# First attention: dense transposed probabilities, attending on 64x32 parts of the array, a v tile between attending and scores, two sets of split x chunks

## The diff under test

- `probT` loses its zero blocks: it is [2, 8, 128] instead of [2, 16, 128]. Nothing is zeroed ahead of the first turn, and the copy out of PSUM takes two copies of 128 x 512 for each t instead of four of 64 x 512.
- The probabilities are laid out as (head group, head, sentence, key), so a transpose of 128 columns holds one head for both sentences. The scores put heads in the rows and sentences in the columns; `beta` becomes one column for each sentence, and scaling and masking takes four instructions of 128 x 512 instead of two of 128 x 1024.
- attend(i) contracts over 64 rows (one sentence) with 64 columns: 64 matmuls of 64x32 weights instead of 32 of 128x32. The two sentences go to two PSUM banks.
- values(i+1) is cut: its tile t=0 is ahead of attend(i), its tile t=1 behind it, ahead of scores(i+1).
- The split x chunks have two sets of tiles, so splitting chunk i+2 waits for the values of chunk i only.

```diff
             def attend(c):
...
                     pe.wait_ge(pt_copied, 2 * c + t + 1)
-                    for h in range(NH0):
-                        e, r = h // 4, h // 2 % 2
-                        mm = nc.tensor.matmul(PS[32 * (h % 4):32 * (h % 4) + 32, o_bank(c) + t, e * P:(e + 1) * P],
-                                              v_sb[:, c % 2, t, h * HD0:(h + 1) * HD0], probT[:, t, 8 * r + 2 * e + h % 2, :],
-                                              start=True, stop=True, skip_group_check=True)
-                    mm.then_inc(pv_done, 1)
+                    for e in range(KD):
+                        for j in range(2):
+                            rows = slice(64 * j, 64 * j + 64)
+                            for hh in range(4):
+                                h = 4 * e + hh
+                                at_col = e * P + t * S
+                                mm = nc.tensor.matmul(PS[32 * hh:32 * hh + 32, o_bank(c) + j, at_col:at_col + S],
+                                                      v_sb[rows, c % 2, t, h * HD0:(h + 1) * HD0],
+                                                      probT[rows, t, 4 * (hh // 2) + 2 * (e // 2) + hh % 2, (e % 2) * S:(e % 2 + 1) * S],
+                                                      start=True, stop=True, skip_group_check=True)
+                mm.then_inc(pv_done, 1)
...
             def turn(i):
...
                 prob_transposes(i, 1)
-                values(i + 1)
+                values(i + 1, 0)
                 attend(i)
+                values(i + 1, 1)
...
             def scores(c):
...
-                            mm = nc.tensor.matmul(PS[64 * j:64 * j + 64, 2 * r + e // 2, at_col:at_col + P],
-                                                  qT[rows, e, b * S:(b + 1) * S], kbd[rows, e, b, :], start=True,
-                                                  stop=True, skip_group_check=True)
+                                out = PS[64 * a:64 * a + 64, 2 * r + half, :].rearrange("p (h c) -> p h c", h=2)
+                                mm = nc.tensor.matmul(out[:, :, b * S:(b + 1) * S],
+                                                      qT[rows, e, b * S:(b + 1) * S], kbd[rows, e, b, :], start=True,
+                                                      stop=True, skip_group_check=True)
...
             def split_x(c):
-                act.wait_ge(v_done, 2 * c)
+                if c >= 2:
+                    act.wait_ge(v_done, 2 * c - 2)
                 act.wait_ge(x_in, 16 * c)
-                nc.scalar.copy(xs[0][:, :, :], xr[:, :, :]).then_inc(x_hi, 1)
+                nc.scalar.copy(xs_of(c)[0][:, :, :], xr[:, :, :]).then_inc(x_hi, 1)
...
             def copy_prob(c, t):
-                if c == 0:
-                    act.wait_ge(zeroed, 1)
-                    act.wait_ge(zeroed_low, 1)
                 act.wait_ge(pt_done, 2 * c + t + 1)
-                for h in range(2):
-                    for j in range(2):
-                        src = PS[64 * h:64 * h + 64, 2 * t:2 * t + 2, :].rearrange("p a (m j q) -> p (a m) j q", j=2, q=S)
-                        dst = probT[64 * j:64 * j + 64, t, :, j * S:(j + 1) * S].rearrange("p (m h) q -> p m h q", h=2)
-                        ins = nc.scalar.copy(dst[:, :, h, :], src[:, :, j, :])
+                for n in range(2):
+                    ins = nc.scalar.copy(probT[:, t, 4 * n:4 * n + 4, :].rearrange("p a b -> p (a b)"),
+                                         PS[:, 2 * t + n, :])
                 ins.then_inc(pt_copied, 1)
...
-            nc.vector.memset(probT[:, 0, :, :], 0.0).then_inc(zeroed_low, 1)
...
             def scale_and_mask(i):
...
                 for t in range(NP_):
-                    out = prob[:, t, :, :].rearrange("p (g h) k -> p g (h k)", h=2)
-                    src = PS[:, 0:KD, :].rearrange("p a (e c) -> p (a e) c", e=2)[:, :, t * P:(t + 1) * P]
-                    m2 = mask[:, :].unsqueeze(1).to_broadcast([P, NH0 // 2, 2 * S])
-                    nc.vector.scalar_tensor_tensor(out, src, beta[:, 2 * i + t:2 * i + t + 1], m2,
-                                                   ALU.mult, ALU.add).then_inc(soft, 1)
+                    for j in range(2):
+                        b = 2 * t + j
+                        ins = nc.vector.scalar_tensor_tensor(prob[:, t, :, :, j, :].rearrange("p g h k -> p (g h) k"),
+                                                             scores_of[:, :, b * S:(b + 1) * S],
+                                                             beta[:, BC * i + b:BC * i + b + 1], m8, ALU.mult, ALU.add)
+                    ins.then_inc(soft, 1)
...
             def split_out(c):
-                for t in range(NP_):
-                    act.wait_ge(pv_done, 2 * c + t + 1)
-                    nc.scalar.copy(oT[0][:, :, t * P:(t + 1) * P],
-                                   PS[:, o_bank(c) + t, :].rearrange("p (e q) -> p e q", e=KD)).then_inc(ot_hi, 1)
+                act.wait_ge(pv_done, c + 1)
+                for j in range(2):
+                    whole, high, _ = out_part(c, j)
+                    nc.scalar.copy(high, whole).then_inc(ot_hi, 1)
```

More of the change, by code:

```diff
@@ L79, in adaln_ffn_kernel @@
         mask = at("mask", 512, [2 * S], F32)
-        beta = at("beta", 1536, [B // 2], F32)
+        beta = at("beta", 1024, [B], F32)
         lut_sb = at("lut_sb", 1600, [LUTN], F32)
@@ L114, in adaln_ffn_kernel @@
         w_raw = [at(f"w_raw{n}", w_at, [KD, D], F32) for n, w_at in enumerate((K1 + 4 * SLOT, K1 + SLOT, o, K3 + 139264))]
-        prob = at("prob", o, [NP_, NH0, S], F32); o += 8192
-        probT = at("probT", o, [NP_, NH0, P], F32); o += 16384
+        prob = at("prob", o, [NP_, KD, 2, 2, S], F32); o += 8192
+        probT = at("probT", o, [NP_, NH0 // 2, P], F32)
+        xs_odd = [at(f"xs_odd{i}", o + 8192 + 4096 * i, [KD, CA], F32R) for i in range(2)]; o += 16384
         oT = [at(f"oT{i}", o + 4096 * i, [KD, CA], F32R) for i in range(2)]; o += 8192
@@ L271, in adaln_ffn_kernel @@
         ident_made = sem("ident_made")
-        zeroed = sem("zeroed")
-        zeroed_low = sem("zeroed_low")
+        ones_made = sem("ones_made")
         beta_ready = sem("beta_ready")
@@ L437, in adaln_ffn_kernel, with rows_of, xs_of @@
             assert step_unit[s + 1] == TREE * (b + 1) and s + 3 <= group_step[g] + b - GROUPS[g][0], b
+        def rows_of(t):
+            return prob[:, t, :, :, :, :].rearrange("p g h j k -> p (g h j) k")
+        def xs_of(c):
+            return xs_odd if c % 2 else xs
         def even(c):
@@ L639, in _ @@
                                     base=0, pattern=[[-1, P]], channel_multiplier=1).then_inc(ident_made, 1)
-            nc.gpsimd.memset(probT[:, 1, :, :], 0.0).then_inc(zeroed, 1)
-            nc.gpsimd.memset(onesr[:, :], 1.0).then_inc(zeroed, 1)
+            nc.gpsimd.memset(onesr[:, :], 1.0).then_inc(ones_made, 1)
             for sb in range(NSB):
@@ L666, in _, with project @@
         def _(pe):
-            def project(w, bank0, done):
+            def project(c, w, bank0, done):
                 for e in range(KD):
@@ L673, in project @@
                         for a, b in PASSES:
-                            mm = nc.tensor.matmul(out, w_sb[w][a][:, k, e * P:(e + 1) * P], xs[b][:, k, :],
+                            mm = nc.tensor.matmul(out, w_sb[w][a][:, k, e * P:(e + 1) * P], xs_of(c)[b][:, k, :],
                                                   start=(n == 0), stop=(n == 3 * KD - 1))
@@ L715, in keys @@
                     pe.wait_ge(v_copied, 2 * c)
-                project(1, k_bank(c), k_done)
+                project(c, 1, k_bank(c), k_done)
             def queries(c):
@@ L721, in queries, with values @@
                     pe.wait_ge(ot_lo, 2 * c - 2)
-                project(0, q_bank(c), q_done)
-            def values(c):
-                if c == NCA - 1:
+                project(c, 0, q_bank(c), q_done)
+            def values(c, t):
+                if t == 0 and c == NCA - 1:
                     pe.wait_ge(y_copied, 2 * c - 2)
-                elif c:
+                elif t == 0 and c:
                     pe.wait_ge(q_copied, 2 * c + 2)
-                for t in range(NP_):
[L731 to L739, removed]
+                n = 0
+                for k in range(KD):
+                    if c == 0 and t == 0 and k % 2 == 0:
+                        part_ready(KD + 2 + k // 2)
+                    for a, b in PASSES:
+                        mm = nc.tensor.matmul(PS[:, v_bank(c) + t, :], xs_of(c)[a][:, k, t * P:(t + 1) * P],
+                                              w_sb[2][b][:, k, :], start=(n == 0), stop=(n == 3 * KD - 1))
+                        n += 1
+                mm.then_inc(v_done, 1)
             def scores(c):
@@ L743, in scores @@
                 pe.wait_ge(k_copied, 2 * c + 2)
-                for e in range(KD):
+                for half in range(KD // 2):
                     for b in range(BC):
[L746 to L749, removed]
```

(72 more changed lines are left out.)

## What the kernel has to compute

```python
# x is (32, 64, 512): 32 sentences of 64 tokens; 16 heads of 32
def proj(x, W):
    y = jnp.einsum('bsd,ed->bse', x, W)
    return y.reshape(b, s, NHEAD, HEAD_DIM).transpose(0, 2, 1, 3)
q, k, v = proj(x, Wq), proj(x, Wk), proj(x, Wv)
beta = jnp.minimum(attention_precision, 4.0)[:, None]     # one number for each sentence
scores = jnp.einsum('bhqd,bhkd->bhqk', q * beta, k) / np.sqrt(HEAD_DIM)
scores = jnp.where(causal, scores, jnp.finfo(scores.dtype).min)
attn = jax.nn.softmax(scores, axis=-1)
out = jnp.einsum('bhqk,bhkd->bhqd', attn, v)
y = jnp.einsum('bsd,ed->bse', out.transpose(0, 2, 1, 3).reshape(b, s, D_MODEL), Wo)
# then: x + FFN whose weights come from a table of 16 values, then a second layer
```

## The kernel as it stood

| | us |
|---|---|
| the profiled execution's own time | 877.43 |
| span of its profile | 875.6 |
| TensorE matmul busy in the span | 851.2 (97%) |
| VectorE busy | 668.6 (76%) |
| ScalarE busy | 377.6 (43%) |

### One profiled run, no edit

One profiled execution on the slowest core, in us unless ns is written; L12 is line 12 of the kernel. 1 busy time (PEld: TensorE's weight loads), 2 busy tenths in 40 slices (PEclk: granted clock), 3 DMA queues, 4 the chain that ended last, 5 costly groups with the idle time before them and its releaser, 6 DMA issues.

```text
span 875.6 us, 13669 instructions
## 1 busy us (share of the span) xinstructions
PE 851.2 (97%) x5384; PEld 714.8 (82%) x5384; DVE 668.6 (76%) x825; ACT 377.6 (43%) x829; POOL 8.7 (1%) x14
## 2 busy tenths in 40 slices
PE   7999999999999999999999999999999999997997
PEld 7899999999887888888888888888887445887996
DVE  5798887988899999989998883435454677877764
ACT  6776887678652312222121211221222012776652
POOL 1000000000000000000000000000001000000000
PEclk9999999999999999999999999999999999998999
DMA  8102111210616101011011001004637433621000
GB/s 280 43 26 67 44 48 44 68 36 13 230 50 227 36 0 37 1 36 36 0 37 32 24 0 61 1 0 179 252 115 270 161 130 144 287 97 49 1 0 24
DMA packets 26163, 69.79 MB, mean 80 GB/s; under 512 B 3201, under 2 KB 11777, under 8 KB 24065
## 3 DMA queue, kind: packets, MB, share of 16 engines
q1 hardware_dynamic: 25632, 67.53, 21.5%
q0 software_dynamic: 480, 1.57, 0.5%
HBM read 55.98 MB, written 13.11 MB: 79 GB/s over the span
## 4 chain that ended last, share of the span: by engine, by line
PE 82%; DVE 9%; ACT 6%; DMA 2%; issue 1%; POOL 0%; SPq 0%; DVEq 0%; ACTq 0%
PE PS L837 26%; PE PS L894 13%; PE PS L1033 7%; PE PS L1141 5%; PE PS L974 4%; PE PS L736 4%; PE PS L674 4%; ACT prob L1233 4%; PE PS L1153 2%; PE PS L1078 2%; PE PS L785 2%; PE PS L689 2%; PE PS L750 1%; PE PS L775 1%; PE PS L952 1%
## 5 line engine op out<-in xcount | busy, mean ns | idle before, releaser
L837 PE MATMUL PS<-ys,wtabA 128*128 (+1 forms) x576 | 135.2, 390 | 1.4 <-DVE hf L1752 0.8
L837 PEld LDWEIGHTS PS<-ys,wtabA 128*128 128x128 f32 x576 | 107.7, 188 | 24.3 <-issue 2.1
L1309 ACT ACTIVATE sg<-PS 128x512 f32<-128x512 f32 x42 | 25.1, 599 | 195.0 <-PE PS L837 195.0
L837 PE MATMUL PS<-ys,wtabB 128*128 (+1 forms) x384 | 89.7, 389 | 0.0
L837 PEld LDWEIGHTS PS<-ys,wtabB 128*128 128x128 f32 x384 | 72.1, 188 | 15.0
L674 PE MATMUL PS<-xs,w_sb 128*128 128x256 f32 x672 | 82.3, 284 | 0.3 <-DVE xs L1657 0.3
L674 PEld LDWEIGHTS PS<-xs,w_sb 128*128 128x128 f32 x672 | 80.9, 192 | 1.6 <-issue 1.6
L1233 ACT ACTIVATE prob<-prob,negmax 128x64 f32<-128x64 f32 x256 | 62.9, 337 | 8.7 <-DVE negmax L1693 8.7
L894 PE MATMUL PS<-hs,wtabA 128*128 128x512 f32 x272 | 66.5, 389 | 0.0
L1752 DVE TENSOR_TENSOR hf<-sg,PS 128x512 f32<-128x512 f32 x42 | 28.9, 688 | 45.3 <-ACT sg L1309 22.0
L894 PEld LDWEIGHTS PS<-hs,wtabA 128*128 128x128 f32 x272 | 51.1, 188 | 10.6
(11 more groups left out here) (229 smaller groups left out, 1449.9 us busy)
## 6 DMA issues: line engine op xcount, KB each, us to landing
idx_raw<-in_idx SPq DMA_DIRECT2D x22, 384.0 KB, 3.1
y_dram<-yc SPq DMA_DIRECT2D x8, 512.0 KB, 3.7
y_raw<-y_dram SPq DMA_DIRECT2D x4, 1024.0 KB, 9.4
h_dram<-h_tile SPq DMA_DIRECT2D x16, 256.0 KB, 2.0
out_rows<-out_tile SPq DMA_DIRECT2D x16, 256.0 KB, 2.1
wo_sb<-in_wo SPq DMA_DIRECT2D x1, 4096.0 KB, 13.5
wg_sb<-in_wgate SPq DMA_DIRECT2D x2, 2048.0 KB, 9.3
wu_sb<-in_wup SPq DMA_DIRECT2D x4, 1024.0 KB, 8.2
```

The lines of the kernel that those rows point to most:

```text
L837: mm = nc.tensor.matmul(PS[:, 4 + 2 * (f % 2) + q, :], w[a][:, q * D + k * P:q * D + (k + 1) * P], ys[b][:, k, bass.ds(c * CF, CF)], start ...
```

## Expected

TensorE was taken to bound the first attention. The terms -6.5 (attend) + 0.6 (switch) + 2 (transposes' waits) - 0.3 (x chunk) gave about -4.5 us, so 871.4 us, with 867.0 to 877.5 us expected 8 times in 10.

## Measured

New time over old: 1.0022, so close to no change.

The change made the kernel slower by about as much as one can measure: 877.86 us, median of 11 runs (876.23 to 879.85), beside 875.57 us before (11 runs, 874.43 to 876.79); ratio 1.0022, 95% interval 1.0012 to 1.0032. So the loss is somewhere between nothing and 0.2%, and the 4.5 us that were forecast as a gain did not come.

What follows compares the result with a forecast made beforehand.

Steps and rivals of the forecast that it cites:

- the four column parts of the array were short, and not the issue of instructions: In attend(i), 64 instructions took 1.89 us, 29.5 ns each, because the array's four column parts limited them.
- The forecast of 0.9 to 1.3 us: attend(i) after the change: 128 instructions on eight parts, 16 rounds of eight, down from 1.89 us.
- the main term: Shorter attend(i) saves 0.6 to 1.0 us in each of 8 chunks, 5 to 8 us, entered as -6.5.
- One more switch between whole-array and part work: In each turn TensorE changes mode once more: about 0.1 us, so 0.6 us lost.
- The wait of the transposes for VectorE: Transposes wait for normalised probabilities: 0.5 to 0.8 us given back in each of three or four turns, 2 us together.
- the 0.1 us forecast: Scaling in four instructions adds about 0.1 us to the chain from scores to normalised probabilities.
- the waits of TensorE as about 3 us: In the first attention TensorE is busy nearly all the time, its waits coming to about 3 us.
- The wait for the split x chunk: TensorE's wait for the split x chunk in the first attention disappears, saving 0.3 us.
- The rival of the prediction: Issue or weight loads keep 29.5 ns each; attend(i) takes 3.8 us, total 890 us; slower by over 0.2%: 0.19.

Runs made afterwards that it cites:

- second comparison: The changed kernel, unaltered, timed and profiled again, against the kernel before: 877.08 us, median of 12 runs, beside 876.67 us; ratio 1.0007 (0.9996 to 1.0017).

## Review

### Why the prediction was wrong

The prediction was 871.4 us, a gain of 4.5 us. Measured were 877.86 us beside 875.57 us, and in a second comparison 877.08 beside 876.67 us. The main cause: the eightfold attending saves 0.47 us in each chunk, about 4 us in 8, not 6.5 us, and the price of having it, the cut of values and the longer chain of VectorE, takes nearly all of that back. Up to the start of the FFN's steady part at 264 us, and with no chance event before it (the second profile of the changed kernel), a gain of 0.4 us is left. The medians did not show even that but lay 0.4 and 2.3 us above those before; the cause of this rest is known only in part.

- **That the four column parts of the array were short, and not the issue of instructions** was right as far as it went. attend fell from 1.89 to 1.42 us though it has twice the instructions. The forecast of 0.9 to 1.3 us took the start of a block, four instructions and a pause, for the pattern of all 128, and had no term for its end. The changed kernel shows 8 ns for the 33 that had lined up and about 9.5 ns for the rest, plus a tail of 0.2 us. This is the first step that failed: the main term, set at 6.5 us, measured 4.0 us (0.47 us in seven chunks and 0.69 us in one, where attending had been 2.10 us). The Trainium skill's "TensorE: Matmul & The Clock Gate", section "Measured speedup vs the span model", gives about 4 ns of issue overhead for each tile; this trace has 8 to 9.5 ns, with a weight load beside each matmul, and the measurement decides.
- **One more switch between whole-array and part work, 0.1 us a turn**: the halves of values take 5.72 us instead of 5.46, about 0.25 us in each of 6 turns, 1.5 us together and not 0.6 us. This term was sized too small. The Trainium skill's "TensorEngine Tiling (Array Packing)", section "Key Properties", says that changing the tiling mode drains the engine, and by that the trace agrees: with the cut undone, values and attending together took 7.05 instead of 7.32 us. What the prediction took for an ornament of the change turned out to be needed: with both tiles of values ahead of attending the kernel took 883.84 us, 0.89% above before, because TensorE stood still for 5.7 us in the middle of the scores, with no data to wait for.
- **The wait of the transposes for VectorE**, put at 2 us together in three or four turns, measured 1.1 us: TensorE's waits for the normalised probabilities rise from 2.6 to 3.7 us in turns 0, 3, 5 and 6. Four scaling instructions take 2.63 us where two took 2.38 us, 0.25 us instead of the 0.1 us forecast, and the kernel before with four scaling instructions and nothing else of the change shows the same 3.7 us. Turns 3 and 5 keep their length (29.04 and 29.02 us before, 29.06 and 29.11 us in the second profile of the changed kernel). A further 0.75 us was given back where the prediction had put nothing, since it counted the waits of TensorE as about 3 us and left out 0.6 us ahead of the first gate_up: that wait grew from 0.60 to 0.99 us, since the loaded y and its split do not come as much earlier, and the wait behind the first product, past 260 us, from 0.76 to 1.12 us, since the product is VectorE's.
- **The wait for the split x chunk, 0.3 us, goes**: it does not. In the second profile of the changed kernel TensorE goes from scores(0) to the next keys and queries in 2.13 us, where a turn without a wait has 1.91 us and the kernel before had 2.32 us. And turn 1 now has the same delay, 2.13 us instead of 1.90 us. Both times TensorE starts 0.10 us after VectorE has ended the low part of that chunk (at 27.32 and 52.09 us). In the first profile, which ran later, only turn 0 has the delay. So in the second profile this term gave nothing.
- **The sum**, from rows: 4.0 (attend) - 1.5 (values) - 1.1 (probabilities) - 0.4 (y) - 0.35 (product) = 0.65 us. The timelines have 0.4 us, with differences of under 0.1 us each for the rest: before the FFN's steady part the changed kernel is 0.84 us ahead, of which it already had 0.43 us at scores(0).
- **The rival of the prediction**, that the small parts do not overlap and the time ends near 890 us, did not happen either. The instructions overlap; what seems to run short is the supply of instructions for the scores, when they follow attending directly.
- **Why slower and not 0.4 us faster.** In the first profile two events cost 3.3 us by scores(1). An index tile landed late and held scores(0) for 1.84 us, once in six profiles with this head, so I take it for chance. And the granted clock fell to half for 3.4 us behind the idle time of turn 0, which the change lengthened from 1.53 to 1.87 us: 1.6 us lost. Four other profiles with an idle time of 1.78 to 1.87 us there kept the full clock. Filling it with seven matmuls moved the median of the changed kernel by 0.3 us only (877.08 to 876.80 us). In a form that splits the last weight part ahead of the second index tile and of the first table units, the time was 879.40 us without the filling and 876.79 us with it (1.0036 and 1.0002 of before). That is more than one such fall costs, so something else probably had a part. Other falls are there: at the wait for the second layer's weights the clock fell in three of eight profiles, those with a wait of 1.97 to 2.47 us and among them the kernel before, and not in the five with 1.34 to 1.77 us; it cost 1.7 us. So a fall in turn 0 is one possible source of the longer times, and how often it comes, and whether the change makes the later falls rarer or more frequent, was not measured. That the changed kernel gains almost nothing is explained; whether it is 0.2% slower or equal, and what would make up the difference, stays open.

### What to carry to other kernels

When matmuls are packed onto more parts of the array, count three things beside the array's time: the spacing of the instructions behind the first burst, the switch into and out of the packed form, and the instructions per microsecond of what follows directly; here two dense stretches in a row left gaps in TensorE's work, as if it had run out of instructions, and a stretch of large matmuls between them took the gaps away. When the engine that is sped up already waits for another in some turns, only the turns without a wait gain: list the turns before multiplying by their number. And on a kernel at 97% a few idle times of about 2 us are worth more care than their length, since behind each the clock may fall, and that costs 1.6 or 1.7 us more. Before two profiles of such a kernel are compared as wholes, look where in each of them the clock fell.

### What the hardware showed that was not expected

- On eight parts of 64x32 TensorE began a pair of weight load and matmul every 8 to 9.5 ns.
- 256 instructions in 1.41 us and then 128 more led to gaps of 0.5 to 1.3 us inside a run of matmuls with no semaphore in it, in six of the seven turns in which scores follow attend directly. A 16 KB packet of the instruction queue began 2.1 to 2.8 us before each gap ended. The seventh turn, with other work ahead of attend, has no gap; why was not tried.
- An idle time of 1.78 to 1.87 us in turn 0 was followed by a fall of the clock in one profile out of five. The other four, with a wait of the same length, kept the full clock. Later in the program it fell at waits of 1.97, 2.02 and 2.47 us for the second layer's weights, not at waits of 1.34 to 1.77 us in the same place, and in all eight profiles at a wait of 4.1 us.
